# Input tiles, laplacian rows and adapter weight halves placed one slot earlier, and the last three mixes moved behind the last second products

## What was changed

- For batches from the fourth after the first on (m > 3), the four kind-0 turns go from slots -5, -3, 0, 1 to -5, -3, -1, 0 relative to the batch's start, and the laplacian's rows from 5, 8, 11, 14 to 4, 7, 10, 13. For m > 2 the last two kind-2 turns go from 16 and 18 to 17 and 19.
- For adapters w >= 2, ScalarE makes the high half of the weights at the start of the slot, ahead of its part of the first product, and VectorE makes the low half at the end of the same slot, where it was in the next slot.
- The mix products of the last three tiles (n = 61, 62, 63) go behind the last second product, one after the other, into banks 2, 0 and 1 of `fp`; what follows them is placed anew. The wait of `PA` for the mix two tiles earlier falls away for the last tile.

```diff
+LAST_MIX = NTILE - 3
+def mix_bank(n):
+    return 2 if n <= LAST_MIX else n - LAST_MIX - 1
-FIRST = {1: (2, 3, 4, 5), 2: (0, 1, 2, 3)}
+FIRST = {1: (2, 3, 4, 5), 2: (0, 1, 2, 3), 3: (-5, -3, 0, 1)}
 def place_front(m):
-    for j, c in enumerate(FIRST.get(m, (-5, -3, 0, 1))):
+    for j, c in enumerate(FIRST.get(m, (-5, -3, -1, 0))):
         SLOT[b + c].append(("T", 0, m, j))
...
-        at(12 + 2 * j, ("T", 2, m, j))
+        at((12, 14, 16 + (m > 2), 18 + (m > 2))[j], ("T", 2, m, j))
 def place_lap(m):
-    for r, c in enumerate({..., 3: (8, 10, 12, 14)}.get(m, (5, 8, 11, 14))):
+    for r, c in enumerate({..., 3: (8, 10, 12, 14)}.get(m, (4, 7, 10, 13))):
 def place_mix(n):
-    at(9, ("T", 4, l, j), ("XS", n))
-    at(11, ("MX", n))
-    c = int(n == NTILE - 2)
-    at(12 + c, ("MA", n))
-    at(13 + c, ("MN", n))
-    at(14 + c, ("MB", n))
-    at(15 + c, ("ST", n))
+    at(9, ("T", 4, l, j))
+    if n < LAST_MIX:
+        at(9, ("XS", n))
+        at(11, ("MX", n))
+        ...                                  # MA, MN, MB, ST at 12, 13, 14, 15
+    else:
+        k = n - LAST_MIX
+        SLOT[NQ + 3 + k].append(("MX", n))
+        if k < 2:
+            at(9, ("XS", n))
+        SLOT[NQ + (6, 7, 9)[k]].append(("MA", n))
+        SLOT[NQ + (6, 8, 10)[k]].append(("MN", n))
+        SLOT[NQ + (7, 9, 11)[k]].append(("MB", n))
+        SLOT[NQ + (8, 10, 12)[k]].append(("ST", n))
+        if k == 0:
+            SLOT[NQ + 8].append(("XS", NTILE - 1))
 # ScalarE, each slot
+                for e in SLOT[g]:
+                    if e[0] == "CW" and e[1] >= 2:
+                        event(e)
                 for e in SLOT[g]:
                     early(e)
                 ...
                 for e in SLOT[g]:
-                    event(e)
+                    if e[0] != "CW" or e[1] < 2:
+                        event(e)
 # VectorE, PA and MN
-                    if n >= 2 and is_mix(n - 2):
+                    if 2 <= n < NTILE - 1 and is_mix(n - 2):
...
-                    dve.wait_ge(s_done, min(n + 2, NTILE))
+                    dve.wait_ge(s_done, n + 2 if n < LAST_MIX else NTILE)
 # VectorE, each slot
                 for e in SLOT.get(g - 1, ()):
-                    if e[0] in ("CW",):
+                    if e[0] == "CW" and e[1] < 2:
                         event(e)
                 for e in SLOT[g]:
-                    if e[0] not in ("CW",):
+                    if e[0] != "CW":
+                        event(e)
+                for e in SLOT[g]:
+                    if e[0] == "CW" and e[1] >= 2:
                         event(e)
 # TensorE, MX
-                    wait(pe, gy_done, nth_mix(n))
-                    pe.matmul(fp[:, 2], ones[:, :], btr[:, :], start=True, stop=False)
+                    bank = fp[:, mix_bank(n)]
+                    if n <= LAST_MIX:
+                        wait(pe, gy_done, nth_mix(n))
+                    else:
+                        pe.wait_ge(yf_done, len(UP))
+                    pe.matmul(bank, ones[:, :], btr[:, :], start=True, stop=False)
```

More of the change, by code:

```diff
@@ L109, in place_lap @@
         at({2: 5, 3: 4}.get(m, 1), ("LX", m))
-    for r, c in enumerate({1: (16, 17, 18, 19), 2: (11, 13, 15, 17), 3: (8, 10, 12, 14)}.get(m, (5, 8, 11, 14))):
+    for r, c in enumerate({1: (16, 17, 18, 19), 2: (11, 13, 15, 17), 3: (8, 10, 12, 14)}.get(m, (4, 7, 10, 13))):
         at(c, ("LP", m, r))
@@ L131, in place_mix @@
     at = lambda c, *events: SLOT[NT * n + c].extend(events)
-    at(9, ("T", 4, l, j), ("XS", n))
-    at(11, ("MX", n))
-    c = int(n == NTILE - 2)
-    at(12 + c, ("MA", n))
-    at(13 + c, ("MN", n))
-    at(14 + c, ("MB", n))
-    at(15 + c, ("ST", n))
+    at(9, ("T", 4, l, j))
+    if n < LAST_MIX:
+        at(9, ("XS", n))
+        at(11, ("MX", n))
+        at(12, ("MA", n))
+        at(13, ("MN", n))
+        at(14, ("MB", n))
+        at(15, ("ST", n))
+    else:
[9 more added lines that the diff above has]
+            SLOT[NQ + 8].append(("XS", NTILE - 1))
 def chunks(kind, first, last):
@@ L819, in event @@
                 if e[0] == "MA":
-                    k = nth_mix(e[1])
+                    n = e[1]
+                    k = nth_mix(n)
                     act.wait_ge(mx_done, k + 1)
-                    act.activation(fp[:, 2], fp[:, 2], ACT.Gelu, scale=1.0 / WS).then_inc(mg_done, 1)
+                    act.activation(fp[:, mix_bank(n)], fp[:, mix_bank(n)], ACT.Gelu, scale=1.0 / WS).then_inc(mg_done, 1)
                 if e[0] == "UA":
@@ L1035, in event @@
                     dve.wait_ge(mg_done, k + 1)
-                    dve.bn_stats(bng, fp[:, 2]).then_inc(gbn_done, 1)
+                    dve.bn_stats(bng, fp[:, mix_bank(n)]).then_inc(gbn_done, 1)
                     wait(dve, grs_done, k * 2)
@@ L1039, in event @@
                     dve.wait_ge(gmv_done, k + 1)
-                    dve.wait_ge(s_done, min(n + 2, NTILE))
-                    stt(y4, fp[:, 2], mvg[:, 0:1], gtr, ALU.subtract, ALU.mult, gy_done)
+                    dve.wait_ge(s_done, n + 2 if n < LAST_MIX else NTILE)
+                    stt(y4, fp[:, mix_bank(n)], mvg[:, 0:1], gtr, ALU.subtract, ALU.mult, gy_done)
                 if e[0] == "MB":
@@ L1234, in event @@
                                 left = ctq[:, j % 2, u, k] if h == 0 else ctp[:, u, k, j * P:(j + 1) * P]
-                                last = pe.matmul(fp[:, 2], left, wts[:, v, NT * h + k], start=False,
+                                last = pe.matmul(bank, left, wts[:, v, NT * h + k], start=False,
                                                  stop=(h == 0 and k == NT - 1 and t == 2))
```

## The program it belongs to

```python
x = x + zX * lap_x(x) + zY * lap_y(x) + zR * x * (1 - x)          # five-point laplacian, reflected edges
for W, b, V, c, g, be in (adapter1[id1], adapter2[id2]):            # weights picked for each batch
    z = relu(x @ W + b)                                             # 512 -> 128
    x = x + layernorm(x + z @ V + c) * g + be                       # 128 -> 512
h   = layernorm(gelu(x @ W1 + b1)) * g1 + be1                       # 512 -> 2048, the first product
phi = layernorm(h @ W2 + b2) * g2 + be2                             # 2048 -> 512, the second product
s = (1 - a[l]) * s + a[l] * phi                                     # l = 0..15, from s_init
if (l + 1) % 4 == 0:                                                # the "mix" of batches 3, 7, 11, 15
    s = layernorm(gelu(concat(s, s_list[l - 2]) @ Wt + bt)) * gt + bet
out[l] = x + s
```

## Where the time went without the edit

| | |
|---|---|
| median of 3 runs | 1758.09 us (1757.28 to 1759.38) |
| the profiled execution | 1755.96 us |
| its span in the profile | 1754.1 us |
| granted TensorE clock, mean | 0.983 |
| TensorE busy | 1646.0 us, 94% |
| VectorE busy | 1323.9 us, 75% |
| ScalarE busy | 939.2 us, 54% |
| GpSimd busy | 859.3 us, 49% |
| chain that ended last | TensorE 44%, VectorE 20%, issue 11%, GpSimd 9%, DMA 6% |

### Its profile

How to read it: one execution, slowest core, us unless ns; L and a number is a source line. 1 busy time by engine, 2 the same in 40 slices (tenths; PEclk the granted TensorE clock), 3 DMA queues, 4 the chain that set the end, 5 groups by cost and what they waited for, 6 DMA issues and landing times.

```text
span 1754.1 us, 25760 instructions
## 1 busy us (share of the span) xinstructions
PE 1646.0 (94%) x7522; PEld 738.2 (42%) x7522; DVE 1323.9 (75%) x2017; ACT 939.2 (54%) x2079; POOL 859.3 (49%) x1088
## 2 busy tenths in 40 slices
PE   3869989899999999999999999999999999999997
PEld 1334434344444444444444444444444444444443
DVE  6897778687876868778775886978777697877433
ACT  4444445466555555665465565556555465665441
POOL 2444546465544645555453655646554474644112
PEclk9979989999999999999999999999999999999999
DMA  9155474877546576565656556675757457575422
GB/s 312 49 115 114 93 148 110 197 134 149 124 92 134 115 157 121 130 146 106 145 109 147 109 113 144 119 161 126 162 101 151 82 117 164 112 136 108 84 55 54
DMA packets 555267, 221.22 MB, mean 126 GB/s; under 512 B 503490, under 2 KB 520162, under 8 KB 552440
## 3 DMA queue, kind: packets, MB, share of 16 engines
q1 hardware_dynamic: 552576, 212.24, 57.5%
q10 hardware_dynamic: 2552, 7.34, 1.1%
HBM read 80.04 MB, written 16.78 MB: 55 GB/s over the span
## 4 chain that ended last, share of the span: by engine, by line
PE 44%; DVE 20%; issue 11%; POOL 9%; DMA 6%; ACT 5%; SPq 3%; DVEq 0%; POOLq 0%; ACTq 0%
PE phi L1161 17%; PE hp L1146 16%; PE fp L1235 5%; POOL tiny L599 4%; PE fp L1120 4%; DVE xr L887 4%; DVE late L887 3%; DVE tiny L922 3%; DVE y L887 3%; DMA ft<-hl 2%; PE fp L1217 2%; DMA x3t<-hl 2%; DVE hl L887 2%; POOL lh L599 2%; POOL xr L599 1%
## 5 line engine op out<-in xcount | busy, mean ns | idle before, releaser
L1161 PE MATMUL phi<-w2s,late 128*128 128x512 f16 x3072 | 708.8, 381 | 4.9 <-DVE w2s L887 4.9
L1146 PE MATMUL hp<-w1s,x3t 128*128 128x512 f16 x3072 | 704.8, 379 | 1.9 <-ACT hp L724 1.9
L599 POOL TENSOR_TENSOR tiny<-tiny 128x1 f32<-128x1 f32 x544 | 263.9, 485 | 667.7 <-DVE tiny L891 428.1
L1161 PEld LDWEIGHTS phi<-w2s,late 128*128 128x128 f16 x3072 | 301.5, 98 | 371.8 <-issue 12.8
L1146 PEld LDWEIGHTS hp<-w1s,x3t 128*128 128x128 f16 x3072 | 300.4, 98 | 365.1 <-issue 4.3
L732 ACT ACTIVATE hp<-hp 128x512 f32<-128x512 f32 x256 | 148.9, 582 | 271.0 <-PE hp L1146 270.7
L724 ACT ACTIVATE hl<-xr 128x512 f16<-128x512 f32 x120 | 75.4, 628 | 286.8 <-DVE xr L887 278.5
L887 DVE SCALAR_TENSOR_TENSOR xr<-y,tiny,xr 128x512 f32<-128x512 f32 x128 | 171.7, 1342 | 20.9 <-issue 18.8
L887 DVE SCALAR_TENSOR_TENSOR late<-hp,late 128x512 f16<-128x512 f32 x187 | 127.6, 682 | 67.7 <-ACT late L739 67.4
L887 DVE SCALAR_TENSOR_TENSOR hl<-xr,hl 128x512 f16<-128x512 f32 x120 | 87.0, 725 | 76.8 <-ACT hl L724 76.8
L1120 PE MATMUL fp<-ft,ws 128*128 128x512 f16 (+1 forms) x396 | 94.5, 396 | 47.9 <-DMA ft<-hl 29.1
(11 more groups left out here) (144 smaller groups left out, 1817.7 us busy)
## 6 DMA issues: line engine op xcount, KB each, us to landing
xin<-in_x SPq DMA_DIRECT2D x16, 1024.0 KB
out<-xr SPq DMA_DIRECT2D x48, 256.0 KB, 3.0
wraw<-in_L_cond_W SPq DMA_DIRECT2D x32, 256.0 KB, 3.1
xin<-in_x SPq DMA_DIRECT2D x32, 252.0 KB
wraw<-in_L_cond_down_w SPq DMA_DIRECT2D x16, 256.0 KB, 2.9
wraw<-in_L_cond_up_w SPq DMA_DIRECT2D x16, 256.0 KB, 3.4
vec<-in_L_cond_ln_g SPq DMA_DIRECT2D x16, 256.0 KB, 3.9
vec<-in_L_cond_ln_b SPq DMA_DIRECT2D x16, 256.0 KB, 5.2
```

The source lines that it names most:

```text
L599: pool.tensor_tensor(out_, a, b, op).then_inc(done, 1)
L1146: last = pe.matmul(h, x3t[:, u, k, j * P:(j + 1) * P], w1s[:, v, k, cols], start=False, stop=(k == NT - 1 and u == 1), skip_group_check=is ...
L1161: last = pe.matmul(phi[:, n % 2], ht[:, q % 4, u, k], w2s[:, v, NT * fc + k], start=(fc == 0 and k == 0 and t == 0), stop=(fc == FB - 1 an ...
```

## Expected

The prediction took TensorE to bound the kernel and summed 16.2 + 14.7 + 3 + 2.6 = 36.5 us, keeping about 80%, 29 us, which gives 1729 us, between 1721 and 1741; chance of faster 0.94.

## Timing with the edit

Faster: a run takes 0.62% less time than it did.

The changed kernel takes 1747.89 us (median of 4 runs, 1746.84 to 1748.89) against 1757.68 us of the kernel before in the same session: 0.9938 of it, 95% interval 0.9924 to 0.9953. That is 9.8 us where 29 were forecast, and outside the range of 1721 to 1741 us. The profiled span went from 1754.1 to 1745.0 us.

A forecast was written before the change was run, and what follows sets the result against it.

The forecast's parts named there:

- TensorE bounds the kernel: Whole span: TensorE busy for 94%; behind the start nearly all its idle time stands before the adapters' down products.
- All 16.2 us for the weight halves go: Down products, 300 to 1700 us: halves made several microseconds earlier remove all 16.2 us of waits, 3.21 us at most each.
- 14.7 us for turned tiles go: Down products from the fourth batch after the first: turns one slot earlier, over 5 us, remove 14.7 of 20.2 us.
- 3 us of slow matmuls go with these waits: Behind two turned-tile waits: twelve matmuls took 4.44 and 4.20 us, otherwise 2.75; about 3 us go.
- The end gives 2.6 us: Last three mixes back to back: TensorE loses only the 2.57 us wait ahead of the last; the chain behind stays.
- About 80% is kept: Discount on the 36.5 us sum: VectorE at 75% and in-order queues make some new short waits, leaving 29 us.
- The strongest way to the other side: ScalarE and GpSimd: earlier rows and weight copies delay GELU or normalisation; 12 batches each return 2.4 and 0.5 us; 1764 us.

## Review

### Why the prediction missed: what the down products gained was lost beside the first laplacian row

The main cause of the measured outcome is one number of the change: the next batch's first laplacian row goes to slot 4 instead of 5. With that one row back in slot 5 and all else changed the kernel took 1726.6 us in place of 1747.9 us, 30.0 us faster than the kernel before (1756.6 us beside it). The rest of the change therefore won about what was forecast for the whole, and the row lost 21.3 us of it (18.8 us by the ratios to the kernel before, as the two were measured in different sessions). That 30.0 comes so near to the 29 us forecast is partly luck, as the terms below were not each worth their size.

Point by point:

- *TensorE bounds the kernel, and its idle time stands before the adapters' down products.* Right: after the change it waits 5.5 us there between 300 and 1700 us, where it waited 20.2 us for turned tiles and 16.2 us for weights; it is busy for 94% of the span as before.
- *All 16.2 us for the weight halves go.* They went. With the weight halves and the moved mixes alone the kernel took 1734.8 us, 21.8 us faster. One place gave its gain back: batch 3's second down product lost its wait of 3.21 us, and the adapter's up products then waited 4.21 us for a seed (3.61 us with the row back in slot 5; with the weight halves and mixes alone the first of them waited 3.55 us for the low half of the bottleneck). Why is open.
- *14.7 us for turned tiles go.* These waits went too, all of them; only batches 2 and 3, whose first turns stay where they were, still wait (8.7 and 5.5 us). In time they were worth less: beside the weight halves and the mixes, the turns and the other three rows took the kernel from 1734.8 to 1726.6 us, 8.2 us.
- *3 us of slow matmuls go with these waits.* The down products' matmuls did take 5.0 us less between 300 and 1700 us (78.5 to 73.5 us), but the new waits brought slow ones elsewhere: 1.2 us at the up products and 2.4 us at the mixes (69.5 to 71.9 us). Net, that is 1.4 us where 3 were forecast.
- *The end gives 2.6 us.* It gave 2.7 us.
- *About 80% is kept; VectorE and the in-order queues turn some into new short waits.* This is the step that failed. Of 36.5 us it allowed 7.5 us to come back, and 26.7 us did. It was a flat discount, drawn from how busy VectorE is and not from what the moved row runs beside. Between 400 and 1690 us, 27.8 us of waits at down products went, and 19.0 us of others came: seeds 2.5 to 15.8 us, first products 1.9 to 6.0 us, second products none to 1.6 us.
- *The strongest way to the other side was the earlier laplacian rows and weight copies standing ahead of other work, at 1764 us.* The rows were the right suspect, but not in the way it was put: VectorE's operations in the next slot became longer while GpSimd ran the row. The weight copies did no such harm.

The chain is: GpSimd starts the row right behind the first tile's statistics, at 1060.24 us in batch 10, and the residual's operation behind it. VectorE's statistics step of slot 5 falls into these two and takes 1.83 and 1.41 us where it takes 0.74 and 0.35 us. The second tile is normalised 2.15 us later, ScalarE's turn waits 5.80 us for it where it waited 2.87 us, and behind the turn stand the GELU of the first product and the fourth up product's seed. In slot 5 the row starts only after that step, as the trace of the run with the row back shows: VectorE at 1051.11 us, GpSimd at 1055.12 us.

```profile
1051.11 0.74 DVE L913 SCALAR_TENSOR_TENSOR late<-late,coef,rows 128x512 f32<-128x512 f32 x1
1051.77 0.35 DVE L913 SCALAR_TENSOR_TENSOR tiny<-tiny 128x1 f32<-128x1 f32 x2
```

```profile
1055.12 1.26 POOL L620 TENSOR_TENSOR x<-xin 128x512 f32<-128x512 f32 x1
```

The times agree in size, though not one for one: the step is long in 12 batches, by 2.0 to 2.15 us in each, some 25 us on VectorE, and 21.3 us were lost. Moving VectorE's own part of the row back changed nothing (1746.6 us). Taking only the fourth seed from behind the turn, with VectorE as slow as before, gave 1738.0 us, 9.9 us less than 1747.9 us, of which up to 2.5 us is gain that has nothing to do with the row. So the seed behind the turn carries a third to a half of the loss. The rest shows at the first products and in slower matmuls; that it comes through the GELUs behind the same turn is argued and was not tested alone. That GpSimd's operations are what lengthens the step rests on what ran beside it in batch 10 and on the row's other parts being cleared, not on a run with GpSimd's work alone removed.

The means to foresee the loss were in the trace of before. VectorE's normalised tile (`xr<-y,tiny,xr`) took 1.67 us beside GpSimd's laplacian (at 1072.65 us) and 0.75 us where GpSimd was idle (at 1079.60 us), and the statistics step's first operation averaged 887 ns over 47 where batch 10 shows it undisturbed at 0.74 us. The question that was not asked was what stands in the slot behind the one that the row moves into.

### What to carry to other kernels

A moved event costs what it runs beside, not only its place in its own queue. Before moving GpSimd work by a slot, look in the trace at what VectorE does during and right behind it, and how long that operation is with and without GpSimd active. The same slowdown behind the adapter's up products left no wait there (with only the weight halves and the mixes changed: 1.68 and 1.18 us at 676.64 us, and 1734.8 us in all). When a large wait goes and the time hardly moves, sum the waits at the next product of the same chain, and put back the moved pieces one number at a time: here the best of all was the change with one 4 turned into a 5.

### What the runs showed of the hardware

- VectorE's operations with both tensors in SBUF could grow beside GpSimd's: 0.74 to 1.83 us for 128x512, and two 128x1 operations from 0.35 to 1.41 us. Operations that read PSUM or a single tensor did not: in the kernel before, `y<-fp,xr` at 1075.69 us and the statistics over `y` at 1076.40 us took 0.68 and 0.69 us beside GpSimd's work from 1075.77 us on, and their means are 684 and 683 ns, and 695 ns, in the two kernels. Nor did every operation of the first kind: `hl<-xr,hl` at 1062.75 us of the changed kernel took 0.75 us beside GpSimd, and 0.69 us at 1072.00 us with GpSimd idle. The Trainium skill's GPSIMD Engine Reference, section 1 (Specifications), says that the SBUF interfaces are shared with VectorE, with contention for, among others, instructions with two SBUF inputs; the 1.83 and 1.41 us agree with it, the 0.75 us does not show it.
- A short wait can cost more than itself, when the clock falls. Behind TensorE's wait of 2.91 us at 568 us the granted clock was 0.50 (1.2 GHz) for the next 3.1 us, where the same matmuls before, behind 0.82 us of waiting, had 1.00 (2.4 GHz): three matmuls took 1.44 in place of 0.81 us and the mix's 24 took 6.09 in place of 5.34 us. Not every wait does this: behind 2.47 us at 1460 us of the kernel before, twelve matmuls took the usual 2.75 us.

The stretch is 568.4 to 571.5 us after and 568.1 to 571.5 us before (busy of each engine, granted clock, DMA share, GB/s):

```profile
568.40:571.50 3.10, 3.02 (x8) 1.13 (x9) 2.93 (x6) 0.00 (x0) 2.33 (x3) 0.50 0.11 22
```

```profile
568.10:571.50 3.40, 3.36 (x16) 1.59 (x17) 1.99 (x3) 0.00 (x0) 3.25 (x4) 1.00 0.15 29
```
